# Silu and product of a chunk's second masked gate ahead of an older gate's split, and the experts' last product one tile later

**Profile.** How to read it: one execution, slowest core, us unless ns; L and a number is a source line. 1 busy time by engine, 2 the same in 40 slices (tenths; PEclk the granted TensorE clock), 3 DMA queues, 4 the chain that set the end, 5 groups by cost and what they waited for, 6 DMA issues and landing times.

```text
span 565.9 us, 7788 instructions
## 1 busy us (share of the span) xinstructions
PE 538.2 (95%) x2922; PEld 431.8 (76%) x2922; DVE 360.6 (64%) x732; ACT 272.8 (48%) x507; POOL 153.5 (27%) x178
## 2 busy tenths in 40 slices
PE   5999999999899999999999989989999999999997
PEld 2665766867688877799789778779987877777775
DVE  4588479968879995665475478778756343454400
ACT  5875303268857245564464363544245544663200
POOL 6240200310837023221021136200022423595000
PEclk9999999999999999999999999999999999999999
DMA  8430233070070120501320020301005341210001
GB/s 350 196 149 1 93 131 147 28 272 1 0 283 7 51 109 16 235 1 20 139 94 1 1 93 1 142 1 52 1 1 196 125 159 51 63 41 1 2 37 38
DMA packets 7381, 47.09 MB, mean 83 GB/s; under 512 B 816, under 2 KB 1072, under 8 KB 4272
## 3 DMA queue, kind: packets, MB, share of 16 engines
q1 hardware_dynamic: 7344, 46.59, 21.6%
HBM read 45.54 MB, written 1.05 MB: 82 GB/s over the span
## 4 chain that ended last, share of the span: by engine, by line
PE 60%; DVE 26%; ACT 7%; issue 4%; DMA 1%; SPq 0%; POOL 0%; DVEq 0%; ACTq 0%
PE bank L470 12%; PE bank L472 11%; PE bank L471 10%; PE bank L559 3%; PE bank L684 2%; DVE STG L1900 2%; PE bank L809 2%; PE bank L1021 2%; PE bank L1022 2%; PE bank L1020 2%; PE bank L772 2%; PE bank L733 2%; DVE CONST L1583 2%; PE bank L481 1%; DMA STG<-in_wq 1%
## 5 line engine op out<-in xcount | busy, mean ns | idle before, releaser
L2023 POOL TENSOR_SCALAR PW<-PW,CONST 128x256 f32<-128x256 f32 x64 | 29.8, 479 | 117.3 <-DVE CONST L1801 108.3
L1962 POOL TENSOR_TENSOR RING<-STG,RING 128x512 fp32r<-128x512 f32 (+1 forms) x27 | 31.6, 1199 | 79.4 <-DVE NX L1477 40.9
L1900 DVE TENSOR_TENSOR STG<-STG,bank 128x512 f32<-128x512 f32 x33 | 22.5, 682 | 33.1 <-ACT STG L1387 33.0
L470 PE MATMUL bank<-XT,RING 128*128 128x512 f32 (+1 forms) x104 | 38.3, 368 | 2.3 <-DVE STG L1900 1.4
L1991 POOL TENSOR_SCALAR STG<-STG,CONST 128x512 f32<-128x512 f32 x24 | 19.5, 833 | 73.5 <-DVE CONST L1591 73.5
L1319 ACT ACTIVATE PW<-bank,CONST 128x256 f32<-128x256 f32 x32 | 15.2, 474 | 50.3 <-DVE CONST L1787 50.3
L472 PE MATMUL bank<-XT,RING 128*128 128x512 f32 (+1 forms) x104 | 37.2, 357 | 0.0
L471 PE MATMUL bank<-XT,RING 128*128 128x512 f32 (+1 forms) x104 | 37.1, 357 | 0.0
L684 PE MATMUL bank<-FCT,XT 128*128 128x512 f32 x128 | 31.5, 397 | 0.7 <-ACT HB L1225 0.5
L712 PE MATMUL bank<-PJT,HT 128*128 128x512 f32 x128 | 30.4, 393 | 0.3 <-issue 0.3
L470 PE MATMUL bank<-WO,CC 128*128 128x512 f32 x64 | 26.4, 413 | 4.1 <-DVE CC L1424 2.6
(11 more groups left out here) (311 smaller groups left out, 1597.2 us busy)
## 6 DMA issues: line engine op xcount, KB each, us to landing
STG<-in_queries SPq DMA_DIRECT2D x4, 2176.0 KB, 8.3
STG<-in_mlp SPq DMA_DIRECT2D x11, 704.0 KB, 4.1
STG<-in_values SPq DMA_DIRECT2D x4, 1280.0 KB, 6.7
STG<-in_fc SPq DMA_DIRECT2D x4, 1024.0 KB, 5.9
STG<-in_pj SPq DMA_DIRECT2D x4, 1024.0 KB, 4.8
STG<-in_fold_qk SPq DMA_DIRECT2D x1, 2048.0 KB, 11.8
STG<-in_fold_vo SPq DMA_DIRECT2D x1, 2048.0 KB, 7.5
WDF<-in_wd SPq DMA_DIRECT2D x2, 1024.0 KB, 6.9
```

What stands on the lines that cost most here:

```text
L470: pe.matmul(o, w[0], m[0], start=start, stop=False, skip_group_check=shared)
L1900: dve.tensor_tensor(hh[k % 2], sg[k % 2], bank[bank_of[x] + 1][:, :], ALU.mult).then_inc(*freed(x))
L1962: last = pool.tensor_tensor(dst[:, s], raw[:, s], high[:, s].bitcast(F32), ALU.subtract)
L2023: last = pool.tensor_scalar(pw[:, b % 4, i, :], pw[:, b % 4, i, :], mxs[:, u + 4 + i:u + 5 + i], 1.0, ALU.mult, ALU.mult)
```

**Starting point.**

| what | value |
|---|---|
| median of 3 runs | 569.62 us (568.33 to 570.19) |
| the profiled execution's own time | 567.9 us |
| its span in the profile | 565.9 us |
| TensorE busy (PE) | 538.2 us, 95% |
| VectorE busy (DVE) | 360.6 us, 64% |
| ScalarE busy (ACT) | 272.8 us, 48% |
| GpSimd busy (POOL) | 153.5 us, 27% |
| granted TensorE clock, all of the span | full speed (2.4 GHz) |

**Computes.**

```python
gate_base = xf @ Wg.T                     # DFF = 1408
up_base = xf @ Wu.T
base_out = silu(gate_base) * up_base @ Wd.T
# 8 experts of rank 16, top 2 by softmax of xf @ Wr.T
for e in experts:
    g_lora = xf @ Ag[e].T @ Bg[e].T * SCALING
    u_lora = xf @ Au[e].T @ Bu[e].T * SCALING
    h = silu(gate_base + g_lora) * (up_base + u_lora)
    acc += (h @ Ad[e].T @ Bd[e].T * SCALING) * expert_w[:, e]
return x + base_out + acc
```

**Modification.** ScalarE and VectorE take gate (f-1, 2) directly after silu and product of gate (f, 0), and split both afterwards; in the first chunk, gate (0, 1) goes ahead of the split of the last masked expert input. TensorE does all of tile 1's down products before the experts' last product of tile 0, and then does that of tile 1 directly behind it. The arithmetic is the same.

```diff
             down(0, range(10, NF))
-            for t in range(T):
-                if t > 0:
-                    down(t, range(NF))
-                if t == 0:
-                    pe.wait_ge(z_made, 1)
-                    pe.wait_ge(bd_in, 16)
+            def expert_out(t):
                 filled(("y4", t), pe.matmul(psum(("y4", t))[:, :], hh[0][:, P * t:P * (t + 1)], bd, start=False, stop=True,
                                             skip_group_check=True))
+
+            down(1, range(NF))
+            pe.wait_ge(z_made, 1)
+            pe.wait_ge(bd_in, 16)
+            expert_out(0)
+            expert_out(1)
+            for t in (2, 3):
+                down(t, range(NF))
+                expert_out(t)
@@ ScalarE @@
             um_highs(2)
+            gate(1)
             um_highs(3)
             for k in range(1, len(gates)):
                 f, n = gates[k]
-                gate(k)
+                if k > 1 and n < 2:
+                    gate(k)
+                if k + 1 < len(gates) and gates[k + 1][1] == 2:
+                    gate(k + 1)
                 gated_high(k)
@@ VectorE @@
             um_low(2)
+            gated(1)
             um_low(3)
-            gated(1)
             gated_low(0)
             gated_low(1)
             weight_sums()
             for k in range(2, len(gates)):
-                gated(k)
+                if gates[k][1] < 2:
+                    gated(k)
+                if k + 1 < len(gates) and gates[k + 1][1] == 2:
+                    gated(k + 1)
                 gated_low(k)
```

**Predicted.** TensorE was taken to bound the gated stage. Closing its base-product waits (4.4 to 4.5 us) and covering the idle time at the end (1.2) made 5.6 us, giving 564.0 us, range 562.4 to 566.6.

**Effect.** New time over old: 0.989, so faster.

The changed kernel takes 562.94 us (median of 5 runs, 562.51 to 563.05) against 569.20 us before (5 runs, 567.81 to 570.19): a ratio of 0.989, 95% interval 0.9874 to 0.9906, so it is faster by 5.4 to 7.2 us.

What follows compares the result with a forecast made beforehand.

Steps and rivals of the forecast that it cites:

- The wait at the base product: Gated stage, eight of nine chunk changes: TensorE's wait for two banks, 0.41 us in the one shown, closes; 4.4 to 4.5 us.
- a row of 3.6: Profile's weight-load row: 3.6 us of TensorE waiting on the bank-freeing multiplication in the last five chunk changes, taken as 3.0.
- their readers come microseconds later: Gated stage: the older gate's cast and remainder move about 0.6 us back, but what reads them comes microseconds later.
- the way to a slower kernel: GpSimd's splitting slows VectorE's remainders to 1.6 us, past their readers; longer wait each chunk, about 571.5 us; slower 0.03.
- The first chunk: First masked gate's new place gains nothing of its own, as the expert product behind it still needs that gate's remainder.
- The end: TensorE's 0.89 us idle for the experts' sum and about 0.3 us refill, covered by another tile's products: 1.2 us.
- The sum: Whole kernel: the gated stage's 4.4 to 4.5 us and the end's 1.2 us, put at 5.6 us gained.

**Why the prediction was right, and which step of it was wrong.**

**Direction and time.** The forecast was 564.0 us with a range of 562.4 to 566.6, faster; measured were 562.94 us against 569.20. The main cause is the new order of both elementwise queues in the gated stage's loop: with that order alone, and neither the first chunk's nor the end's change, the kernel took 564.23 us against 567.82, 3.6 us of the roughly 5.1 that the whole change gains at full clock (runs with a mean granted TensorE clock of 0.999 or 1.000).

**The wait at the base product: right.** The prediction said that VectorE's multiplication, which frees a pair of PSUM banks, stood behind an older gate's cast (on ScalarE) and remainder (the low part, on VectorE), that TensorE lost 0.41 us to it in a chunk, and that the loss would close. In the trace after, the multiplication looked at starts 1.05 us behind its gate's last product (1.84 before), and in all eight places the base product follows at its plain pace. Both queues were needed. With VectorE's order alone the kernel gained 2.1 us (565.94 against 568.02 at full clock); with ScalarE's alone it lost 3.9 (571.88 against 568.02), because the product then stood behind a remainder that waited for a later cast. The size was good too: 4.4 to 4.5 us were put on the eight waits, 4.3 is what their matmul starts add up to. (For the last five, the prediction made 3.0 us of a row of 3.6 less 0.1 each, which is 3.1; by their starts they are 2.8.)

**The step that failed: "their readers come microseconds later".** The prediction put no price on moving casts and remainders back by about 0.6 us. For the older gate's own remainder that holds: the base's down products read it only in the last chunk. Two things were left out, and both make the experts' down product wait.

First, the second masked gate's remainder stands right behind the older gate's in VectorE's queue, and its reader now comes sooner, because TensorE no longer stops. In the first of three chunks in which GpSimd splits down weights, TensorE comes to that reader 2.95 us after the gate's last product where it was 3.74, but the remainder ends only at 2.89 where it was 3.19: the two remainders, now both beside that split from start to end, take 1.57 and 1.78 us (1.13 and 1.60 before). This happens in three chunks: three new waits of together 0.69 us. With GpSimd's split of the down weights cut to 8 columns of each piece the changed kernel took 562.08 us where it took 562.94, and these three waits were gone.

Second, in the last chunk the move is not 0.6 us: the first masked gate's remainder now stands behind the second one's product, which waits for TensorE, and starts 4.7 us after its own gate's product where it was 0.8. That is a fourth wait, 0.24 us.

The first of these is what the prediction named as the way to a slower kernel, but it was three waits and not one in each chunk; both together cost 0.9 us, where that way to 571.5 us needed 7.5 more than the forecast. So the loop gained about 3.5 us by the trace and not 4.4.

**The first chunk: nearly right.** The prediction gave nothing for putting the first masked gate ahead of the last expert input's remainder, as the expert products behind it still need that gate's own remainder. From that gate's expert product to the next chunk's, the changed kernel takes 5.95 us and the one with only the loop's order 6.20: 0.25 us gained, by these two traces alone. The second masked gate's expert product behind it starts 0.6 us earlier, and most of that comes back as a wait of 0.38 us at the experts' down product, which reads that remainder.

**The end: right.** 1.2 us were expected from putting another tile's products before the experts' last product. With the end changed alone the kernel took 566.57 us against 568.02 at full clock, 1.45 us less, and its trace shows 1.1 us.

**The sum, and some luck.** 5.6 us were forecast. The trace has 3.45 for the loop, 0.25 for the first chunk and 1.1 for the end, 4.8, and 4.97 between the two traces of before and after from the first gate on. The times at full clock give 5.1 (568.02, median of 17 runs, against 562.94). The medians of the first comparison give 6.3, as its runs of the kernel before reach up to 570.19; that those had a lower clock is likely by their times but not shown, as their clocks were not recorded. The forecast took its 5.6 us from such a median, 569.62, which is 1.6 above the one at full clock. From 568.02 the same sum gives 562.4. So 564.0 lies 1.1 us above the measured time because of where it started, with the gain put 0.5 too high working against that.

**What to carry to other kernels.**

When an engine takes its work in order, a product that frees a buffer should not stand behind a step that waits for another engine; look for the instruction right ahead of the releasing one and what that one waited for. Two engines that hand work to each other have to be reordered together: here one order alone gained 2.1 of 3.6 us, and the other alone lost 3.9. And where work is moved back, price its readers, and those of what stands behind it in the queue, in the stretch where these instructions are slowest, not where they are typical.

**What the runs showed of the hardware.**

Beside GpSimd's splitting, VectorE's remainder of 128x512 fp32 elements, whose two inputs are both in SBUF, took 1.29 to 1.33 us on average from 480 to 520 us, and 0.68 to 0.69 once GpSimd's split of the down weights was cut to 8 columns of each piece; the multiplication of the same size, which reads one input from PSUM, took 0.684 and 0.686 us in the two. The page "SBUF — State Buffer" of the Trainium skill says under "Who interferes with whom" that a VectorE instruction with two SBUF inputs contends with a GpSimd instruction that reads SBUF, and one with at most one SBUF input, outside the two-port modes, does not; the two traces agree.

The other thing was the clock at the very start. In the traced run of the kernel with only the end changed, TensorE stood still for 1.90 us before 14.48 us, and then the granted clock (the third figure from the right, ahead of the DMA share and GB/s) fell to 0.50 of full speed, the level of 1.2 GHz. The busy times are those of PE, PEld, DVE, ACT and POOL, each with its count of instructions:

```profile
12.00:14.00 2.00, 0.58 (x2) 0.00 (x0) 1.97 (x3) 1.98 (x5) 1.36 (x1) 1.00 1.07 459
14.00:16.00 2.00, 1.52 (x3) 0.77 (x4) 2.00 (x4) 1.94 (x5) 2.00 (x2) 0.87 0.89 377
16.00:18.00 2.00, 2.00 (x5) 1.01 (x4) 1.69 (x11) 1.94 (x5) 0.18 (x1) 0.50 1.01 426
18.00:20.00 2.00, 2.00 (x8) 1.60 (x7) 0.57 (x4) 0.60 (x2) 0.00 (x0) 0.77 0.99 420
```

Its first gated expert product came at 427.21 us where the kernel before, at full clock throughout, has it at 425.70. That is 1.5 us lost some 500 us ahead of the first instruction that the edit moves, and as much as the edit gains. The runs of this kernel fall in two groups 2 us apart, six with a mean granted clock of 0.997 and four with at least 0.999; without that column the median (568.34 against 568.09) would read as no gain at all. Why more runs of this kernel lost the clock than of the kernel before (two of nineteen) is not shown.
